# Attention with another order on TensorE and a lead of 26 maxima units, and a projection that spreads inverse sums by products

**Profile.** One profiled execution on the slowest core, in us unless ns is written; L12 is line 12 of the kernel. 1 busy time (PEld: TensorE's weight loads), 2 busy tenths in 40 slices (PEclk: granted clock), 3 DMA queues, 4 the chain that ended last, 5 costly groups with the idle time before them and its releaser, 6 DMA issues. The chain is left out here.

```text
span 3358.6 us, 64285 instructions
## 1 busy us (share of the span) xinstructions
PE 2939.7 (88%) x22780; PEld 1824.2 (54%) x22781; DVE 2353.8 (70%) x3762; ACT 1885.9 (56%) x3407; POOL 613.3 (18%) x974
## 2 busy tenths in 40 slices
PE   5888888875999999999999999957578999999970
PEld 4667666763333333333333333346466888888860
DVE  5676666665999999999999999545684444444436
ACT  3555556640788888888888888812232333333320
POOL 1222222110000000000000000001133444444430
PEclk7988999985999999999999999977788999999995
DMA  1322333332122222222222222178431111111129
GB/s 35 113 97 94 103 112 106 106 107 89 54 68 67 67 67 68 65 66 66 65 66 66 65 66 66 39 234 276 141 108 38 50 50 50 50 50 50 50 70 368
DMA packets 194469, 299.39 MB, mean 89 GB/s; under 512 B 31432, under 2 KB 117728, under 8 KB 194288
## 3 DMA queue, kind: packets, MB, share of 16 engines
q1 hardware_dynamic: 150496, 219.27, 20.4%
q0 software_dynamic: 18176, 52.45, 4.8%
q10 hardware_dynamic: 25616, 25.23, 2.2%
HBM read 167.28 MB, written 127.40 MB: 88 GB/s over the span
## 5 line engine op out<-in xcount | busy, mean ns | idle before, releaser
L819 DVE TENSOR_REDUCE b_mxq<-b_p_m 128x1 f32<-128x1024 f32 x1024 | 1242.8, 1224 | 92.5 <-PE b_p_m L843 84.4
L759 ACT ACTIVATE b_probs<-b_p_e 128x512 f32<-128x512 f32 x2048 | 1113.7, 601 | 202.4 <-PE b_p_e L887 83.0
L843 PE MATMUL b_p_m<-b_kst,b_qst 64*128 64x512 f32 x2048 | 758.0, 452 | 28.6 <-DMA b_vst<-v_d 23.5
L887 PE MATMUL b_p_e<-b_qst,b_kst 64*128 64x512 f32 x2048 | 762.2, 447 | 1.0 <-ACT b_probs L759 1.0
L860 PE MATMUL b_p_o<-b_probs,b_vst 128*32 128x256 f32 x8208 | 642.5, 390 | 0.4 <-ACT b_probs L759 0.4
L887 PEld LDWEIGHTS b_p_e<-b_qst,b_kst 64*128 64x128 f32 x2048 | 310.6, 184 | 433.0 <-ACT b_probs L759 363.6
L860 PEld LDWEIGHTS b_p_o<-b_probs,b_vst 128*32 128x32 f32 x8208 | 168.1, 108 | 346.0 <-issue 217.7
L1436 ACT ACTIVATE d_act<-d_p_up 128x512 f32<-128x512 f32 x136 | 81.2, 597 | 486.8 <-PE d_p_up L1498 486.8
L843 PEld LDWEIGHTS b_p_m<-b_kst,b_qst 64*128 64x128 f32 x2048 | 307.2, 188 | 60.3 <-DVE b_mxq L819 36.5
L790 POOL DMA_DIRECT2D o_d<-b_oT x64 | 36.2, 566 | 1260.6 <-ACT b_oT L749 1260.6
L1513 PE MATMUL d_p_y<-w2T,d_hT 128*128 x1096 | 258.7, 379 | 0.8 <-ACT d_hT L1430 0.8
(11 more groups left out here) (255 smaller groups left out, 4024.2 us busy)
## 6 DMA issues: line engine op xcount, KB each, us to landing
b_qst<-qk_d SPq DMA_DIRECT2D x384, 64.0 KB
b_kst<-qk_d SPq DMA_DIRECT2D x384, 64.0 KB
x1y_d<-a_x1y SPq DMA_DIRECT2D x32, 512.0 KB, 4.2
qk_d<-a_hi SPq DMA_DIRECT2D x32, 512.0 KB, 2.8
qk_d<-a_lo SPq DMA_DIRECT2D x32, 512.0 KB, 3.7
v_d<-a_v_s SPq DMA_DIRECT2D x16, 1024.0 KB, 6.9
b_vst<-v_d SPq DMA_DIRECT2D x64, 256.0 KB
o_d<-b_oT POOLq DMA_DIRECT2D x64, 256.0 KB, 2.8
```

The costliest lines, as they stand in the source:

```text
L759: nc.scalar.activation(probs[e // 2 % 4][:, (e % 2) * 512:(e % 2 + 1) * 512], p_e[(slot(e) if more1 else e) % EB][:], ACT.Exp, scale=SCALE ...
L819: V_.reduce_max(mxq[half][:, h, qt:qt + 1], p_m[j % 2][:], AX.X).then_inc(s["m_red"], 1)
L843: mm(p_m[j % 2][:, kh * 512:(kh + 1) * 512], qst[r][rows(h), qt * P:(qt + 1) * P], kst[r][rows(h), kh * 512:(kh + 1) * 512], start=True, s ...
L887: mm(p_e[u % EB][:], kst[r][rows(h), kt * P:(kt + 1) * P], qst[r][rows(h), a * 512:(a + 1) * 512], start=True, stop=True).then_inc(s["e_ps ...
```

**Starting point.**

| what | value |
|---|---|
| median of 3 runs | 3360.84 us (3356.83 to 3362.13) |
| the profiled execution | 3360.25 us, span 3358.6 us |
| TensorE busy (PE) | 2939.7 us, 88% |
| VectorE busy (DVE) | 2353.8 us, 70% |
| ScalarE busy (ACT) | 1885.9 us, 56% |
| GpSimd busy (POOL) | 613.3 us, 18% |
| row maxima on VectorE (L819) | 1242.8 us for 1024, mean 1224 ns |
| exponentials on ScalarE (L759) | 1113.7 us for 2048, mean 601 ns |

**Task.**

```python
# x: (8, 1024, 256) float32
x = x + gated_linear_attention(layernorm(x))      # stage 1
y = rmsnorm(layernorm(x)) * ln1_w
q, k, v = (y @ w.T for w in (wq, wk, wv))         # 16 heads of 16
scores = einsum('bqhd,bkhd->bhqk', q, k) / 4
probs = softmax(scores, axis=-1)                  # stage 2, over 1024 keys
o = einsum('bhqk,bkhd->bqhd', probs, v)
h = y0 + o.reshape(B, S, H) @ wo.T                # stage 3, y0 = layernorm(x)
# rmsnorm, gate, top 2 of 8 experts                 end of stage 3
# silu(x @ w1.T) * (x @ w3.T) @ w2.T per expert, weighted sum: stages 4 to 6
```

**Modification.** In attention the loop on TensorE is written out as a fixed order of score products, maximum products, value products and the transpose. The maxima run 26 units ahead of the scores, no longer two whole pairs (32 units). The transpose moves from unit 5 of a pair to unit 9, the evacuation of the output on ScalarE from after the fourth to after the fifth exponential, and the probabilities have six buffers for four. The rows of maxima take two DMAs instead of four. The inverse sums are split into two float32r parts, each stored. In the projection each half loads two 16x512 tiles of inverse sums instead of one spread over 128 partitions by the DMA, and two products with a 48x128 tile of zeros and ones spread them; VectorE multiplies straight from PSUM. The residual sum is made in two instructions, and TensorE waits for each half of it on its own. In the diff, unchanged lines, semaphore names and empty lines are mostly left out.

```diff
@@ -629,6 +629,8 @@
...
+    BUFS = 6
+    NEG_AT = 20
@@ -649,16 +651,17 @@
...
-    probs = [sb(f"probs{r}", [P, N]) for r in range(4)]
+    probs = [sb(f"probs{r}", [P, N]) for r in range(BUFS)]
...
+    den_part = [sb(f"den_part{k}", [P, BEFORE, 64], f32r) for k in range(2)]
...
@@ -666,11 +669,11 @@
...
-    NEG_AT = 10
+    UNITS = 16 * PAIRS
+    LEAD = 26
     def slot(e):
-        return e if e <= NEG_AT else e + 1
+        return e if e < NEG_AT else e + 1
     def column(j):
@@ -684,10 +687,6 @@
-    def ahead(i, r):
-        return (i + 1, r - 2) if r >= 2 else (i, r + 2)
...
@@ -709,9 +708,8 @@
             for h in range(2):
-                for k in range(2):
-                    sp.dma_start(qst[r][R * h + 48 + k:R * h + 49 + k, :].bitcast(f32).rearrange("o (c j) -> o c j", c=8),
-                                 nm[half][16 * h + 8 * k:16 * h + 8 * k + 8, :].bitcast(f32)).then_inc(s[f"m_in{r}"], 16)
+                sp.dma_start(qst[r][R * h + 48:R * h + 50, :].bitcast(f32).rearrange("k (c j) -> k c j", c=8),
+                             nm[half][16 * h:16 * h + 16, :].bitcast(f32)).then_inc(s[f"m_in{r}"], 16)
         for r in range(RING):
@@ -727,14 +725,15 @@
...
             if more1:
-                maxima((r + 1) % 2, (r + 1) % RING, pair * SLOTS + (NEG_AT + 5))
+                maxima((r + 1) % 2, (r + 1) % RING, pair * SLOTS + (NEG_AT + 4))
         pairs(sp, body)
...
-        sp.dma_start(rd_d[0:n_batches - 1].rearrange("b a g (c j) -> (g c) (b a) j", c=8), den[:]).then_inc(s["den_out"], 16)
-        sp.wait_ge(s["den_out"], 16)
+        for k in range(2):
+            sp.dma_start(rd_d[k, 0:n_batches - 1].rearrange("b a g (c j) -> (g c) (b a) j", c=8), den_part[k][:].bitcast(f32)).then_inc(s["den_out"], 16)
+        sp.wait_ge(s["den_out"], 32)
@@ -752,15 +751,16 @@
             for e in range(4 * KT):
+                step = pair * KT + e // 4
-                if e % 2 == 0:
-                    act.wait_ge(s["pv_done"], pair * KT + (e // 4 + 1))
-                nc.scalar.activation(probs[e // 2 % 4][:, (e % 2) * 512:(e % 2 + 1) * 512], p_e[(slot(e) if more1 else e) % EB][:], ACT.Exp, scale=SCALE).then_inc(s["e_done"], 1)
-                if e == 3:
+                if e % 2 == 0 and step >= BUFS // 2:
+                    act.wait_ge(s["pv_done"], step + 3 - BUFS // 2)
+                nc.scalar.activation(probs[(2 * step + e % 4 // 2) % BUFS][:, (e % 2) * 512:(e % 2 + 1) * 512], p_e[(slot(e) if more1 else e) % EB][:],
+                                     ACT.Exp, scale=SCALE).then_inc(s["e_done"], 1)
+                if e == 4:
-                if e == NEG_AT and more1:
-                    negated(pair + 1, (r + 1) % 2, (NEG_AT + 1) % EB)
+                if e == NEG_AT - 1 and more1:
+                    negated(pair + 1, (r + 1) % 2, NEG_AT % EB)
         pairs(act, body)
@@ -803,8 +803,8 @@
-        V_.memset(probs[2][:], 1.0)
-        V_.memset(probs[3][:], 1.0).then_inc(s["start"], 1)
+        V_.memset(probs[BUFS - 2][:], 1.0)
+        V_.memset(probs[BUFS - 1][:], 1.0).then_inc(s["start"], 1)
@@ -818,17 +818,15 @@
-        for pair in range(2):
+        for pair in range(PAIRS):
             for j in range(16):
-                reduce(pair, pair, j)
-        def body(pair, i, r, more1, more, more3):
-            if more:
-                for j in range(16):
-                    reduce(pair + 2, r % 2, j)
-        pairs(dve, body)
+                reduce(pair, pair % 2, j)
-        V_.reciprocal(den[:], den[:]).then_inc(s["den_done"], 1)
+        V_.reciprocal(den[:], den[:]).then_inc(s["den_rec"], 1)
+        dve.wait_ge(s["den_rec"], 1)
+        V_.tensor_copy(den_part[0][:], den[:]).then_inc(s["den_hi"], 1)
+        dve.wait_ge(s["den_hi"], 1)
+        V_.tensor_tensor(den_part[1][:], den[:], den_part[0][:].bitcast(f32), ALU.subtract).then_inc(s["den_done"], 1)
@@ -849,63 +847,79 @@
-        def values(r, kt, part, read):
+        def values(step, part):
+            pair, kt = step // KT, step % KT
             if part == 0:
-                pe.wait_ge(s["e_done"], read)
+                pe.wait_ge(s["e_done"], pair * SLOTS + (slot(4 * kt + 3) if pair < PAIRS - 1 else 4 * kt + 3) + 4)
+            if kt == 0 and part == 0:
+                pe.wait_ge(s["oT_done"], pair + 1)
...
                 for a in range(2):
-                    last = mm(p_o[32 * (2 * h + a):32 * (2 * h + a) + 32, at:at + 256], vst[r if kt >= 0 else (r - 1) % RING][:, kt % KT, h, :],
-                              probs[(2 * kt + h) % 4][:, a * 512 + at:a * 512 + at + 256], start=(kt == 0 and part == 0), stop=(kt == -1), skip_group_check=True)
+                    last = mm(p_o[32 * (2 * h + a):32 * (2 * h + a) + 32, at:at + 256], vst[step // KT % RING][:, step % KT, h, :],
+                              probs[(2 * step + h) % BUFS][:, a * 512 + at:a * 512 + at + 256], start=(step % KT == 0 and part == 0), stop=(step % KT == KT - 1), skip_group_check=True)
             if part == 1:
-        for pair in range(2):
-            loaded(pair, 0)
-            for r in range(RING) if pair else (0,):
-                pe.wait_ge(s[f"rows{r}"], 32)
-            for half in range(32):
-                max_half(pair, pair, half)
-            if pair == 0:
+        def max_next(half):
+            pair, r = half // 32, half // 32 % RING
+            if half % 32 == 0:
+                loaded(r, pair // RING)
+                if pair < RING:
+                    pe.wait_ge(s[f"rows{r}"], 32)
+            max_half(pair, r, half % 32)
+        for half in range(2 * LEAD):
+            max_next(half)
+            if half == 2 * 20:
...
             for g in range(4):
-                mm(p_o[32 * g:32 * g + 32, part * 256:part * 256 + 256], vst[RING - 1][:, 0, 0, :], probs[2][:, 0:256], start=(part == 0), stop=False, skip_group_check=True)
+                mm(p_o[32 * g:32 * g + 32, part * 256:part * 256 + 256], vst[RING - 1][:, 0, 0, :], probs[BUFS - 2][:, 0:256], start=(part == 0), stop=False, skip_group_check=True)
         def body(pair, i, r, more1, more, more3):
-            i2, r2 = ahead(i, r)
-            pe.wait_ge(s[f"m_in{r}"], i * 64 + 64)
-            if more:
-                loaded(r2, i2)
-            def scores(kt, e):
-                h, a, u = e // 2, e % 2, slot(4 * kt + e) if more1 else 4 * kt + e
+            pe.wait_ge(s[f"m_in{r}"], i * 32 + 32)
+            def scores(e):
+                kt, h, a, u = e // 4, e % 4 // 2, e % 2, slot(e) if more1 else e
-            for kt in range(KT):
-                for half in range(2):
-                    scores(kt, 2 * half)
-                    if more:
-                        max_half(pair + 2, r2, 4 * kt + 2 * half)
-                        max_half(pair + 2, r2, 4 * kt + 2 * half + 1)
-                    if 4 * kt + 2 * half == NEG_AT and more1:
-                        pe.wait_ge(s["e_done"], pair * SLOTS + (NEG_AT + 2))
-                        max_transpose(pair + 1, (NEG_AT + 1) % EB)
-                    scores(kt, 2 * half + 1)
-                    read = pair * SLOTS + ((slot(4 * kt - 1) if more1 else 4 * kt - 1) + 4)
-                    if kt == 1 and half == 0:
-                        continue
-                    if kt == 1:
-                        pe.wait_ge(s["oT_done"], pair + 1)
-                        values(r, 0, 0, read)
-                    values(r, kt - 1, half, read)
+            def maximum(n):
+                if 32 * pair + n + 2 * LEAD < 2 * UNITS:
+                    max_next(32 * pair + n + 2 * LEAD)
+            def value(n):
+                values(pair * KT - 1 + n // 2, n % 2)
+            def turned():
+                if more1:
+                    pe.wait_ge(s["e_done"], pair * SLOTS + (NEG_AT + 1))
+                    max_transpose(pair + 1, NEG_AT % EB)
+            scores(0); maximum(0); maximum(1); scores(1); scores(2); maximum(2); scores(3); maximum(3); value(0)
+            scores(4); maximum(4); value(1); scores(5); maximum(5); maximum(6); scores(6); maximum(7); scores(7); value(2); value(3)
+            scores(8); maximum(8); maximum(9); scores(9); value(4)
+            scores(10); maximum(10); maximum(11); scores(11); value(5)
+            scores(12); maximum(12); scores(13); maximum(13); value(6)
+            scores(14); maximum(14); scores(15); maximum(15); value(7)
+            scores(16); maximum(16); scores(17); maximum(17); value(8)
+            scores(18); maximum(18); scores(19); maximum(19); turned(); value(9)
+            scores(20); maximum(20); scores(21); maximum(21); value(10)
+            scores(22); maximum(22); maximum(23); scores(23); value(11)
+            scores(24); maximum(24); maximum(25); scores(25); value(12)
+            scores(26); maximum(26); scores(27); maximum(27); value(13)
+            scores(28); maximum(28); scores(29); maximum(29); value(14)
+            scores(30); maximum(30); maximum(31); scores(31); value(15)
         pairs(pe, body)
         for part in range(2):
```

(83 more changed lines are left out.)

**After the run.** Change in run time: -2.4%.

The changed kernel takes 3280.46 us (3275.59 to 3283.31) against 3359.45 us (3356.83 to 3362.13), four runs each: a ratio of 0.9763, 95% interval 0.9746 to 0.978. That is 79 us less; the profiled executions differ by 81.7 us (3358.6 to 3276.9).

The account below looks back on a forecast made before the run. The prediction took VectorE's maxima to bound attention and transfers to nearly bound the projection. From 3361 us it took 58 (pairs), 8 (lead) and 19 (projection) and added 2 (split sums): 3278 us, range 3253 to 3306.

Parts of the forecast that it names:

- The gain of attention lies around the transpose and around the evacuation: Attention, each pair: 1.05 us beyond the maxima lies around the transpose and the output's evacuation; 0.9 us a pair goes.
- The feared way to slower: Attention: order stops score and maximum products pairing, 0.3 us more a pair; projection's byte saving lost; about 3375 us, slower 0.03.
- Six buffers for the probabilities have a part in it: Attention: six probability buffers join the new order in bringing a pair to 19.8 us; no size of their own.
- VectorE sets the pace, 16 maxima need 19.65 us, so a pair takes 19.8 us: Attention: VectorE's row maxima, 1.23 us each, bound a pair; 20.71 falls to 19.8 us, 58 us less over 64 pairs.
- the last pair but one, without maxima, still took 20.47 us: Attention, trace before: quoted as showing TensorE's own cycle hardly shorter than the 20.71 us pair.
- A lead of 26 maxima units for 32 saves 8 us: Ahead of attention's first pair: six fewer maxima units at 1.33 us each, 8 us less.
- The split of the inverse sums costs 2 us: Near attention's end: two added VectorE passes and a second store, mostly hidden, 2 us more.
- The bytes of the spread load are 1.7 us a half at the loop's mean rate: Projection: spread load falls from 512 KB to 64 KB, by bytes 1.7 us less; counted 1.2 a half, 19 us over 16.
- the 11.4 that the prediction made of 3.15 MB at 275 GB/s: Projection, before the change: a half moves 3.15 MB near the transfer limit, so takes 11.4 us.
- TensorE takes back 0.5 us a half for the two spreading products: Projection: two more TensorE products a half, in a row with the rest, cut the saving from 1.7 to 1.2 us.

**Why the total was right and two of its terms were not.**

**The main cause.** Of the 82 us between the profiled executions, 41 come from 64 pairs of heads that take 20.03 in place of 20.68 us, 9 from the start of the attention stage, and 33 from 15 halves of the projection that take 8.70 in place of 10.89 us (the stretch between the two stages gives 3 back, the one after them saves 1.5). With the attention part alone the kernel took 3311 us against 3359. In attention TensorE's fixed order of products sets the pace, and the new order is 0.65 us a pair shorter: 0.41 for the transpose, which no longer parts a pair of products, and 0.24 for the start of the pair. In the projection a load that kept only about half of the DMA engines busy is gone, and with it the wait for the tile queued behind it. The predicted total was 3278 us, the measured one 3280, and that closeness is luck: attention saved 17 us less than predicted and the projection 14 us more.

**The gain of attention lies around the transpose and around the evacuation: right.** With the transpose put back between two maximum products and a score product, a pair took 0.41 us more; with the old order of the first eight score products and the early evacuation, 0.24 more (the order and the evacuation were put back together, so the 0.24 is not split between them). They add up to the 0.65 gained. In a full group a score product and a maximum product run side by side, on the two halves of the array's rows: both start at 1498.62 us. The transpose took the partner from the second score product, and that group took 1.88 us for 1.45, and 1.88 again when it was put back. The feared way to slower, that the new order keeps these products from pairing, did not come about. The Trainium skill says in "TensorE: Matmul & The Clock Gate", section "Part 3: Packing small matmuls — row/col tiling", that products at different row positions run concurrently; the trace agrees with these starts.

**Six buffers for the probabilities have a part in it: right, though the sum gave them no term of their own.** With four, and all else as changed, a pair took 20.54 us. The new order issues the last value product of the pair before only behind the fifth score product, and the fifth exponential then waited 0.78 us for its buffer. The new start of a pair needs the two more buffers; without them it is worse than the old start, which took 20.27 us with six buffers.

**VectorE sets the pace, 16 maxima need 19.65 us, so a pair takes 19.8 us: wrong, and the cause of the 17 us too many.** The maxima stand back to back at 1.23 us because TensorE delivers one each 1.23 us. With reductions of 0.96 us in place of 1.22 the pair still took 20.03 us, and VectorE waited for TensorE 732 times in 1050 us instead of 105. The trace of before held a sign of this, which the prediction quoted and did not use: the last pair but one, without maxima, still took 20.47 us. ScalarE was busy 936 of 1050 us in the changed kernel and TensorE all of them; no run made the exponentials faster, so that ScalarE is not the limit is read from these shares and not shown by a run. The floor is TensorE's sequence: 12 groups of 1.23 us, the transpose's 0.22 and 5.09 us for the first eight score products with their value products (1507.11 to 1512.20 us) are 20.07. Before, that first part took 5.30 us. From the trace of before alone, TensorE's groups and 0.2 us for the transpose would have given 19.9 us if the first part, too, became four groups of 1.23 us, and 20.3 if it stayed at 5.30; the measured pair lies between them and the prediction's 19.8 below both. It forecast 0.9 us a pair and 0.65 came: 64 x 0.25 us is the 16 us missing.

**A lead of 26 maxima units for 32 saves 8 us: right in size.** From the first reduction to the first evacuation it took 46.6 us before (810.6 to 857.2) and 38.6 after (809.7 to 848.3), 8.0 less; 0.9 of the 8.9 us lie ahead of the stage, where nothing changed. No run changed the lead alone, and the first evacuation also moved behind one more exponential.

**The split of the inverse sums costs 2 us: the size fits, the cause is not shown.** From the last evacuation to the first `base` took 33.8 us before and 36.7 after, but 34.8 to 36.2 in the other runs without added loads and 35.2 with the old projection and unsplit sums. The two added VectorE passes end at 2122.1 us, ahead of the last evacuation at 2130.5.

**The bytes of the spread load are 1.7 us a half at the loop's mean rate: the cause is right, the size wrong, 19 us for 33.** The transfer is the cause, as the prediction said, but its bytes at the mean rate do not give its price. Put back into the changed kernel with nothing reading it, it cost 2.49 us a half (8.70 to 11.19). That is 0.3 more than the 2.19 that the change gained; here it ran beside the small loads, and where the 0.3 comes from was not followed up. (A half took 10.89 us before and not the 11.4 that the prediction made of 3.15 MB at 275 GB/s: in the loop's 163 us 44.3 MB passed, 2.95 a half.) The same 512 KB as two plain loads of 128 rows cost 1.06, and as 8 groups of 16 different rows 2.44 (11.14 us). So repeating a row is not what is dear. What the two dear forms share, and the cheap one does not, is an access pattern whose outermost count is 8, and the traces show what it does: while these loads led the queue at the start of the stage, the mean busy share of the 16 DMA engines was 0.53 with either dear form and 0.99 with the plain loads. The Trainium skill states in "DMA: Bandwidth & Descriptors", section "Why a DMA increments its semaphore by 16 and not by 1", that a transfer uses the largest number of engines up to 16 that divides the slowest dimension of both sides, here 8. The trace agrees: 0.53 and 0.99 are near 8 and 16 engines of 16. The small loads that the change makes instead have 16 rows.

**TensorE takes back 0.5 us a half for the two spreading products: not borne out.** No run took them away, but TensorE's busy time did not grow: it was busy 118 of 131 us in the loop after, 121 of 163 before. The granted clock rose from 0.81 to 0.88, that is, the engine was more of the time at the higher of its levels of 1.2 and 2.4 GHz, and the median projection product fell from 522 to 379 ns. Before, it stood idle 22.3 us for VectorE's sum, which stood idle 31.6 us for the x1y tile queued behind the spread load; after, 0.3 us and none. The residual sum in two instructions, which could have shortened the same chain, gave nothing measurable: with one instruction a half took 8.66 us and the kernel 3278 us.

**What to carry to other kernels.**

An engine whose instructions stand back to back need not be the bottleneck, as another may feed it at that rate: look at a stretch without it before its rate goes into a sum. Where products pair up by their place in the array, place everything that cannot pair (a transpose, a lone product) between full groups, and check that the buffers reach as far as the new order. Price a load by its access pattern too: one with an outermost count of 8 cost over twice what the same bytes in 128 rows did. And compare a prediction with its result term by term: here the total fitted while two terms missed.

**What the runs showed of the hardware.**

The same 512 KB added to a loop near the limit of its transfers cost 1.06 us as 128-row loads and 2.44 to 2.49 us with an outermost count of 8, whether its rows repeat or not, and in the loop the DMA engines' mean busy share was 0.97 with the first and 0.85 with the second (8 groups of different rows). Where these loads ran with little beside them the share was 0.99 against 0.53. The loads of the heads' outputs in both kernels have this pattern too; another form of them was not tried.

A 64-row score product and a 64-row maximum product on the other half of the rows start together, and with eight value products they repeat every 1.23 us at the full granted clock. A transpose between them made this 1.88 us, at the end of the group 1.45.
